# Signs in q's rotary tables, and a masked minimum scaled by 1/rms as the exponential's bias

### Which function is being tuned?

```
x = x + base(x) + 2 * lora(x, gates)
q = rope(rmsnorm(x @ Wq.T) * q_norm_w)          # 32 heads of 128
k = rope(rmsnorm(x @ Wk.T) * k_norm_w)          # 8 heads of 128
k_all, v_all = [cache, new]                     # 640 keys
scores = q @ k_all.T / sqrt(128)
scores = where(valid, scores, -1e30)            # cached keys past the length are masked
probs  = softmax(scores)
x = x + (probs @ v_all) @ Wo.T
```

### What does the change do?

The tables for q get a minus sign, so that the score banks hold the negated scores. The mask is +1e30 instead of -1e30. The pass over the scores computes (score + mask) * (1/rms), writes it and keeps the minimum, and now waits for 1/rms. The exponential takes that minimum as its bias and the constant -1 as its scale. The product that made the bias, and its semaphore, are gone. One small VectorE operation in the first stage is added, and two change places.

```diff
-NEG = -1e30
+MASKED = 1e30
...
 def exps(t, j, h):
     g = 2 * t + j
-    act.wait_ge(bias_ready, 4 * g + h + 1)
-    nc.scalar.activation(pr[:, h, :], pr[:, h, :], ACT.Exp, bias=nbias[:, h:h + 1],
-                         scale=rq[:, j, h:h + 1], accum_out=sums[:, h:h + 1]).then_inc(exp_done, 1)
+    act.wait_ge(min_done, 4 * g + h + 1)
+    nc.scalar.activation(pr[:, h, :], pr[:, h, :], ACT.Exp, bias=mins[:, h:h + 1],
+                         scale=-1.0, accum_out=sums[:, h:h + 1]).then_inc(exp_done, 1)
...
 def table_weights():
     nc.vector.tensor_scalar(wn[:, 2, :], wn[:, 2, :], math.sqrt(HD), None, ALU.mult)
-    step(nc.vector.tensor_scalar(wn[:, 1, :], wn[:, 0, :], -1.0, None, ALU.mult))
-    nc.vector.tensor_copy(wn[:, 1, 0:half_hd], wn[:, 0, 0:half_hd])
+    step(nc.vector.tensor_copy(wn[:, 1, :], wn[:, 0, :]))
+    nc.vector.tensor_scalar(wn[:, 1, 0:half_hd], wn[:, 0, 0:half_hd], -1.0, None, ALU.mult)
     step(nc.vector.tensor_scalar(wn[:, 3, :], wn[:, 2, :], -1.0, None, ALU.mult))
+    nc.vector.tensor_scalar(wn[:, 0, :], wn[:, 0, :], -1.0, None, ALU.mult)
...
-def head_max(t, j, h):
+def head_min(t, j, h):
     g = 2 * t + j
     dve.wait_ge(scores_done, 4 * g + h + 1)
     if h == 0:
         dve.wait_ge(mask_ready, g + 1)
+        dve.wait_ge(rq_ready, g + 1)
     wait(dve, pT_done, UNITS * (g - 1) + h + 2)
     hold(dve)
     nc.vector.tensor_tensor_reduce(out=pr[:, h, :].rearrange("p (a n) -> p a n", a=2), in0=bS,
                                    in1=mask[:, j, :].rearrange("p (a n) -> p a n", a=2),
-                                   scale=1.0, scalar=-3e38,
-                                   op0=ALU.add, op1=ALU.max,
-                                   accum_out=maxs[:, h:h + 1]).then_inc(max_done, 1)
-    dve.wait_ge(max_done, 4 * g + h + 1)
-    dve.wait_ge(rq_ready, g + 1)
-    nc.vector.scalar_tensor_tensor(nbias[:, h:h + 1], maxs[:, h:h + 1], -1.0, rq[:, j, h:h + 1],
-                                   ALU.mult, ALU.mult).then_inc(bias_ready, 1)
+                                   scale=rq[:, j, h:h + 1], scalar=3e38,
+                                   op0=ALU.add, op1=ALU.min,
+                                   accum_out=mins[:, h:h + 1]).then_inc(min_done, 1)
```

More of the change, by code:

```diff
@@ L102, in build @@
         kr1, kr2, kr, ksq = (kwork[:, i, :] for i in range(2, 6))
-        maxs, nbias, sums, rinv = (small[:, 4 * i:4 * i + 4] for i in range(4))
+        mins, sums, rinv = (small[:, 4 * i:4 * i + 4] for i in (0, 2, 3))
         ssq = small[:, 16:24].rearrange("p (j h) -> p j h", j=2)
@@ L156, in build @@
             sem(n) for n in ("kv_copied", "k_squared", "rk_ready", "kr_ready"))
-        max_done, bias_ready, exp_done, rinv_ready, normalised = (
-            sem(n) for n in ("max_done", "bias_ready", "exp_done", "rinv_ready", "normalised"))
+        min_done, exp_done, rinv_ready, normalised = (
+            sem(n) for n in ("min_done", "exp_done", "rinv_ready", "normalised"))
         mask_ready, vc_split, vn_split, added = (sem(n) for n in ("mask_ready", "vc_split", "vn_split", "added"))
@@ L465, in scores @@
                     pe.wait_ge(qT_lo, g + 1)
-                wait(pe, max_done, 4 * g + h)
+                wait(pe, min_done, 4 * g + h)
                 qh = [qT[:, j, a, h, :] for a in range(2)]
@@ L1088, in make_mask @@
                 dve.wait_ge(rope_in[m], 16 * uses)
-                nc.vector.tensor_scalar(mask[:, m, 0:CACHE], keyno[:, :], rope[:, m, 4 * HD:4 * HD + 1], NEG,
+                nc.vector.tensor_scalar(mask[:, m, 0:CACHE], keyno[:, :], rope[:, m, 4 * HD:4 * HD + 1], MASKED,
                                         ALU.is_ge, ALU.mult).then_inc(mask_ready, 1)
@@ L1160, in turn @@
                     if this:
-                        head_max(t, j, 0)
+                        head_min(t, j, 0)
                     if prev:
@@ L1166, in turn @@
                     if this:
-                        head_max(t, j, 1)
+                        head_min(t, j, 1)
                         head_sum(t, j, 0)
@@ L1174, in turn @@
                         head_sum(t, j, 1)
-                        head_max(t, j, 2)
+                        head_min(t, j, 2)
                     if nxt:
@@ L1184, in turn @@
                     if this:
-                        head_max(t, j, 3)
+                        head_min(t, j, 3)
                         probs_lo(t, j, 0)
```

### What does the profiler show before the change?

How to read it: one execution, slowest core, us unless ns; L and a number is a source line. 1 busy time by engine, 2 the same in 40 slices (tenths; PEclk the granted TensorE clock), 3 DMA queues, 4 the chain that set the end, 5 groups by cost and what they waited for, 6 DMA issues and landing times.

```text
span 1264.6 us, 27744 instructions
## 1 busy us (share of the span) xinstructions
PE 1215.5 (96%) x7292; PEld 1069.6 (85%) x7292; DVE 1004.8 (79%) x2451; ACT 935.5 (74%) x1926; POOL 859.8 (68%) x1110
## 2 busy tenths in 40 slices
PE   8979999999999999999999999999999999999997
PEld 6757888888888888888888888888888888888885
DVE  5788687888788888888888888788888888888874
ACT  3347687787787877877888777788777878777774
POOL 0756777777677777777777776777777767767740
PEclk9999999999999999999999999999999999999999
DMA  6553233223222332333233322322333232212200
GB/s 199 134 188 98 67 99 102 78 88 98 85 77 98 102 99 67 100 100 95 66 100 100 101 73 89 102 83 79 98 102 97 69 97 90 78 55 94 95 22 25
DMA packets 70760, 116.50 MB, mean 92 GB/s; under 512 B 26697, under 2 KB 34249, under 8 KB 70737
## 3 DMA queue, kind: packets, MB, share of 16 engines
q1 hardware_dynamic: 54352, 82.62, 20.2%
q0 software_dynamic: 16384, 33.59, 9.1%
HBM read 107.77 MB, written 8.39 MB: 92 GB/s over the span
## 4 chain that ended last, share of the span: by engine, by line
PE 86%; DVE 5%; issue 4%; POOL 2%; SPq 1%; ACT 1%; DMA 1%; DVEq 0%; POOLq 0%; ACTq 0%
PE bO L390 10%; PE bO L392 10%; PE bO L391 10%; PE bT L539 10%; PE two_banks L390 6%; PE two_banks L392 6%; PE two_banks L391 6%; PE bQ L390 5%; PE bQ L391 5%; PE bQ L392 5%; PE bW L529 2%; PE bK L481 2%; PE bW L516 2%; PE bK L392 2%; PE bK L391 2%
## 5 line engine op out<-in xcount | busy, mean ns | idle before, releaser
L1288 POOL DMA_INDIRECT vraw<-in_L_cond_v_cache,kidx x256 | 249.1, 973 | 154.8 <-DVE vs L880 95.3
L1278 POOL DMA_INDIRECT kraw<-in_L_cond_k_cache,kidx x256 | 251.6, 983 | 95.6 <-issue 95.0
L745 ACT ACTIVATE pr<-pr,small 128x640 f32<-128x640 f32 x256 | 235.6, 920 | 42.6 <-DVE small L1062 29.5
L1055 DVE CUSTOM_DVE_ANT_0 pr<-two_banks,mask 128x640 f32<-128x640 f32 x256 | 209.6, 819 | 60.3 <-PE two_banks L392 53.1
L750 ACT ACTIVATE pr<-pr,small 128x640 f32<-128x640 f32 x256 | 210.2, 833 | 17.4 <-DVE small L1068 16.3
L880 DVE TENSOR_TENSOR pt<-bT,pt 128x512 fp32r<-128x512 f32 x320 | 212.7, 681 | 1.2 <-ACT pt L651 1.2
L651 ACT ACTIVATE pt<-bT 128x512 fp32r<-128x512 f32 x320 | 187.5, 607 | 27.0 <-PE bT L539 27.0
L539 PE MATMUL bT<-ident,pr 128*128 128x128 f32 x1280 | 181.4, 272 | 2.7 <-ACT pr L750 1.8
L390 PE MATMUL two_banks<-kT,qT 128*128 128x320 f32 x512 | 171.8, 336 | 5.1 <-DVE pt L880 1.4
L539 PEld LDWEIGHTS bT<-ident,pr 128*128 128x128 f32 x1280 | 150.3, 140 | 13.9 <-ACT pr L750 2.0
L392 PE MATMUL two_banks<-kT,qT 128*128 128x320 f32 x512 | 158.7, 310 | 0.0
(11 more groups left out here) (187 smaller groups left out, 3034.4 us busy)
## 6 DMA issues: line engine op xcount, KB each, us to landing
xs<-xT_scratch SPq DMA_DIRECT2D x62, 512.0 KB
rope<-rope_scratch SPq DMA_DIRECT2D x64, 256.5 KB, 3.5
wraw<-in_L_cond_Wo SPq DMA_DIRECT2D x29, 256.0 KB, 2.9
wraw<-in_L_cond_Wq SPq DMA_DIRECT2D x28, 256.0 KB
kraw<-in_L_cond_k_cache,kidx POOLq DMA_INDIRECT x256
vraw<-in_L_cond_v_cache,kidx POOLq DMA_INDIRECT x256, 2.6
xT_scratch<-pt SPq DMA_DIRECT2D x6, 512.0 KB, 2.7
acc<-in_x SPq DMA_DIRECT2D x8, 256.0 KB, 7.5
```

What stands on the lines that cost most here:

```text
L745: nc.scalar.activation(pr[:, h, :], pr[:, h, :], ACT.Exp, bias=nbias[:, h:h + 1], scale=rq[:, j, h:h + 1], accum_out=sums[:, h:h + 1]).the ...
L1055: nc.vector.tensor_tensor_reduce(out=pr[:, h, :].rearrange("p (a n) -> p a n", a=2), in0=bS, in1=mask[:, j, :].rearrange("p (a n) -> p a n ...
L1278: nc.gpsimd.indirect_dma_start(kraw[:, j, c, :], None, key_rows, bass.IndirectOffsetOnAxis(ap=kidx[:, j, c:c + 1], axis=0)).then_inc(k_in[ ...
L1288: nc.gpsimd.indirect_dma_start(vraw[:, j, c, :], None, value_rows, bass.IndirectOffsetOnAxis(ap=kidx[:, j, c:c + 1], axis=0)).then_inc(v_i ...
```

### How fast was the old version?

| | before |
|---|---|
| median of 3 runs | 1262.63 us |
| span of the profiled execution | 1264.6 us |
| TensorE matmul busy | 1215.5 us (96%) |
| VectorE busy | 1004.8 us (79%) |
| ScalarE busy | 935.5 us (74%) |
| GpSimd busy | 859.8 us (68%) |
| masked pass over the scores, 256 of them | 209.6 us, mean 819 ns |
| exponential, 256 of them | 235.6 us, mean 920 ns |

### Did it help?

Change in run time: -1.5%.

The changed kernel takes 1243.2 us (1241.65 to 1244.2, 4 runs) and the kernel before, run beside it, 1262.2 us: a ratio of 0.985 (0.9833 to 0.9868), 19.0 us less.

What follows compares the result with a forecast made beforehand. The prediction took TensorE to set the pace where the change acts; 1.6 us in 8 waits, 0.3 at fill and empty and 0.5 in short stalls summed to 2.4 us, so 1260.3 us, range 1256.0 to 1263.4.

Steps and rivals of the forecast that it cites:

- TensorE sets the pace and VectorE's time is mostly slack: Two 36 us stretches mid-kernel: TensorE busy 35.94 us, VectorE about 29.5; VectorE time freed there mostly gains nothing.
- the 18.9 of 20: From 1180 us on, without weight work, the prediction had TensorE busy for 18.9 of 20 us.
- The product costs 0.16 us, and its removal brings the exponential 0.2 us and VectorE's next split 0.12 us earlier: Per head, read at one head's end: 30 to 50 us of chain over 256 heads, nearly all hidden under TensorE.
- TensorE's 8 waits for the splits: Before the value products TensorE waits 11.0 us for VectorE's probability splits; 0.2 us off each wait, 1.6 us in all.
- short stalls elsewhere, 0.5 us: In the steady part, short stalls that TensorE's busy figure hides: 0.5 us gained.
- 0.3 us where the pipeline fills and empties: At the kernel's start and end, 0.3 us gained.
- The three terms: Gains of 1.6 us in 8 waits, 0.3 us at fill and empty, 0.5 us in short stalls; stated sum 2.4 us.
- The pass stays at 0.82 us: The big pass over the scores, with a per-partition scale instead of a constant, was expected to stay at 0.82 us.
- The way named for a slower result: Pass some 0.15 us longer, score banks released later in every head: about 1266 us; slower by over 0.2% had chance 0.08.
- The new wait for 1/rms is free: The pass's wait on 1/rms costs nothing: value ready at 614.27 us, pass starts at 617.68.

### Why was the prediction wrong?

**The main cause.** The kernel went from 1262.2 to 1243.2 us, where 1260.3 was forecast. The removed product was a VectorE instruction with two SBUF inputs, and in the second head of a group it came while GpSimd made its two passes over q with the rotary tables. VectorE was held in it until a pass had ended. In the seven late groups and in two others that was the second pass: 1.90 us in a late group for an instruction of 0.16 us, and the two splits of probabilities behind it came too late for TensorE's value products, which waited 1.13 us. Those nine groups gave 16.1 us of the 24.9 between the profiled executions. In nearly all the others the hold ended with the first pass, mostly after about half a microsecond, and cost nothing that shows.

Putting just this product back into the changed kernel, in the second heads alone and with nobody using it, brought the time up to 1266.2 us, beside 1263.25 for the kernel before; its runs had a lower granted clock, and the one at the clock of the changed kernel's took 1259.05 us, 16 us above the 1243.2, with 16.9 us in the ten groups where the hold reached the second pass. The same product in the three other heads cost nothing (1237.6 us). Writing it in the kernel before with one tensor input gave 1251.1 us, beside the same 1263.25, with the chain as long as ever. Halving GpSimd's passes in the kernel before cut the hold from 1.90 to 0.69 us and the time to 1244.5 us, beside 1264.28, part of which may be the GpSimd work saved.

**The second cause.** A smaller part of the gain, of unsure size, goes with the step that left each head's chain (the wait for the row reduction and the product): with such a step put back in every head, in a form that isn't held, the changed kernel took 1256.0 us, some 10 us more, and ordinary groups 14 to 39 took 451.0 us against 447.0. The product of before is 0.05 us shorter than the one put back; those groups took 448.6 us with it.

The Trainium skill, page "SBUF — State Buffer", section "SBUF: two separate sides", says that VectorE and GpSimd share a pair of SBUF ports as an exclusive lock, and that a VectorE instruction with two SBUF inputs and a GpSimd instruction that reads SBUF block each other for a whole instruction. The traces agree on who is held: two SBUF inputs are (1.90 us), one tensor input (at most 217 ns in 256) and a split with one input in PSUM are not (0.66 to 0.70 us in 320). They agree only in part on how long: 48 products were let go at the end of GpSimd's first pass, but ten were held across two GpSimd instructions. In group 14 the product had even begun 0.24 us before the first pass, at 311.97 us, while a gather of GpSimd ran (311.24 to 312.19), and was held through both passes.

Point by point:

- *TensorE sets the pace and VectorE's time is mostly slack.* Nearly right in the middle: ordinary groups gained 0.1 us for each two. It fails at the end. In the seven late groups, without weight preparation, TensorE was busy 18.9 of 20 us, and after the change 20.0 of 20; it had waited 1.0 to 1.2 us in each, and they gave 9.7 us. The forecast saw the 18.9 of 20 and did not ask what made the missing 1.1 us.
- *The product costs 0.16 us, and its removal brings the exponential 0.2 us and VectorE's next split 0.12 us earlier.* This is the step that failed. The figure came from the fourth head of the last group, where GpSimd had no work left. The line's durations were 158, 160 and 2808 ns (minimum, median, maximum), and the products of second heads lasted 37.8 us longer in all than at the usual length. The sum took 0.2 us off each of TensorE's 8 waits for the splits, 1.6 us; they vanished whole, 11.0 us, and the idle time ahead of the value products fell from 13.8 to 1.6 us.
- *Nothing more than short stalls elsewhere, 0.5 us.* Mis-sized twice. In groups 14 and 40 GpSimd paused 1.9 us between two gathers where 0.3 is usual, its passes came later, and the product was held 2.8 us: 3.2 us lost each time, gone after the change, although GpSimd pauses just as long. (It pauses so every 13 groups; in groups 27 and 53 of the kernel before the product was through, in 0.16 us, before the late passes began.) And the ordinary groups from 14 to 39 and from 40 to 56 gave 2.6 us, the second cause above.
- *0.3 us where the pipeline fills and empties, and the sum.* The three terms make 2.4 us, which from 1262.63 is 1260.2 and not 1260.3 us. At the end, behind the 63rd of the matmuls that mark the groups, 1.6 us were gained (49.3 to 47.7); the start scatters too much between kernels to be read.
- *The pass stays at 0.82 us.* Wrong: with its factor from a column its mean is 880 ns, 61 ns longer. No run puts the shorter pass back alone, so its price is not known; it did not outweigh the gain. The way named for a slower result was this one with 0.15 us; less than half of that came.
- *The new wait for 1/rms is free.* Nothing speaks against it: in the changed kernel most of the idle time ahead of the pass ends with TensorE's scores (66.4 of 78.0 us), and none of it is put down to GpSimd.
- *Not foreseen:* the exponential is 91 ns shorter with a constant scale. With the scale from a column again the changed kernel took 1243.5 us, so this is no part of the gain that shows. The Trainium skill, page "ScalarE: Activation LUTs", section "What ACT_TABLE_LOAD costs", gives about 93 ns for each column operand in place of a constant, which the trace bears out (91 ns).

**What stays open.** The shares are not exact. The nine groups with long holds gave 16.1 us of the profiled difference, but changing the form of the product alone gave 0.83% of 1.5%: its trace has 14.6 of the 16.1 us in those nine groups, and loses 1.7 in the ordinary ones, where the new form is 0.05 us longer in every head and the step stays. Why the changed kernel with three unused products in a group was some 5 us faster than without them was not tried. Nor was why the hold ends with GpSimd's first pass in one group and with its second in another. It isn't the moment at which the product comes up: one that came 0.61 us after the start of the first pass was let go at its end (621.04 us, 0.69 us long), one that came 0.67 us after it was held through both (1184.77 us, 1.90 us long). Why the granted clock was lower with the product back in the second heads isn't known either.

### What carries over to other kernels?

Before a small instruction is priced by its median, look at its maximum, and sort its records by their place in the loop: 0.16 us in three heads of a group and up to 2.8 us in the second are two different prices. A long duration of this kind is in no list of waits; the sign was that the instruction ended within 0.03 us of one of another engine. Here a VectorE instruction with two SBUF inputs, small as it was, was a bad thing to have ahead of urgent work while GpSimd computed. What helped was to give it one tensor input and a scalar column, or to have the held instruction behind the urgent work, as happened to the split of the cached values; splits that took one input from PSUM were never held. Ask also what a hold delays: some 50 short ones cost nothing, ten long ones 16 us. Where the engine that sets the pace is busy for all but 1 us of a period, that 1 us is the first thing to explain.

### What did the runs show of the hardware?

- A VectorE product on 128x1 with two SBUF inputs lasted 1.90 us in a late group and 2.81 us in group 14 beside GpSimd's two tensor passes of 1.3 us, 0.16 us without them; in 48 groups it ended with the first pass, in ten with the second; the same arithmetic with one tensor input and a column as scalar took 212 to 217 ns, 256 times of 256.
- The masked pass with its factor from a column took 880 ns on 128x640, with a constant 819 ns.
- An exponential on 128x640 took 829 ns with a constant scale and 921 ns with a scale from a column, its bias coming from a column in both.
- GpSimd paused 1.9 us between two gathers, where 0.3 us is usual, every 13 groups, in both kernels.
- After the pass the next VectorE instruction started as the accumulator was read (1164.18 us for both); one that waited for the pass's own result started 0.12 us after it (1184.65 and 1184.77).
